# A two-layer cross-attention and mixture-of-experts kernel: every engine's calls put in another order

**Trace summary.** The page is one execution under the profiler, slowest core; times in us unless marked ns, Lnnn a source line. Parts: engine busy times, 40 slices in busy tenths (PEclk is TensorE's granted clock), DMA queues, the critical chain, the costliest instruction groups (busy, mean ns, idle before and its releaser), DMA issues.

```text
span 368.6 us, 8707 instructions
## 1 busy us (share of the span) xinstructions
PE 301.0 (82%) x3436; PEld 223.2 (61%) x3441; DVE 286.4 (78%) x659; ACT 182.5 (50%) x343; POOL 200.9 (54%) x218
## 2 busy tenths in 40 slices
PE   3597797889978996969975998996978878977870
PEld 2294576776857785867764985885634654653420
DVE  4379667997898576897779679739799999998571
ACT  3133414345965476564675466675363544561431
POOL 6274427662574358532776512787578635943515
PEclk9759698999998999889999599999899899999995
DMA  7993596050506101000110000120100000000000
GB/s 189 247 357 85 161 268 177 0 147 3 148 2 166 44 16 44 16 17 14 45 30 16 2 16 15 24 66 30 44 15 3 2 28 2 2 29 2 0 28 31
DMA packets 29756, 23.34 MB, mean 63 GB/s; under 512 B 2741, under 2 KB 27155, under 8 KB 29715
## 3 DMA queue, kind: packets, MB, share of 16 engines
q1 hardware_dynamic: 28691, 20.68, 19.8%
q0 software_dynamic: 1024, 2.10, 2.3%
HBM read 19.63 MB, written 3.15 MB: 62 GB/s over the span
## 4 chain that ended last, share of the span: by engine, by line
DVE 37%; PE 20%; issue 18%; POOL 15%; SPq 4%; ACT 2%; DMA 2%; POOLq 0%; DVEq 0%; ACTq 0%
DVE SC L1657 7%; POOL shared L496 6%; PE PB L1099 5%; POOL SC L445 5%; DVE mx L1659 4%; DVE acc L1887 3%; DVE f_xn L1605 3%; DVE a_xn L1605 3%; DVE rc L1664 3%; PE SP L1080 3%; SPq L234 2%; PE EBK L1200 2%; PE SP L1061 2%; PE HBK L1251 1%; DVE X L1855 1%
## 5 line engine op out<-in xcount | busy, mean ns | idle before, releaser
L445 POOL TENSOR_TENSOR SC<-SC,mx 128x1232 f32<-128x1232 f32 x32 | 72.0, 2250 | 94.1 <-DVE mx L1659 94.0
L683 ACT COPY PT<-SP 128x512 f32<-128x512 f32 (+1 forms) x96 | 44.2, 525 | 25.8 <-PE SP L1080 24.5
L675 ACT ACTIVATE SC<-SC 128x1232 f32<-128x1232 f32 x32 | 39.4, 1233 | 26.8 <-POOL SC L445 26.6
L1080 PE MATMUL SP<-ident,SC 128*128 128x128 f32 x320 | 44.9, 288 | 9.4 <-ACT SC L675 4.9
L1080 PEld LDWEIGHTS SP<-ident,SC 128*128 128x128 f32 x320 | 38.4, 149 | 17.1 <-ACT SC L675 9.0
L1659 DVE TENSOR_REDUCE mx<-SC 128x16 f32<-128x1232 f32 x32 | 46.0, 1436 | 1.1
L496 POOL DMA_INDIRECT shared<-slab,rows x32 | 32.8, 1025 | 14.6 <-issue 8.6
L1664 DVE RECIPROCAL rc<-PB 128x128 f32<-128x128 f32 x32 | 30.4, 949 | 7.8 <-PE PB L1099 7.7
L1186 PE MATMUL HBK<-ein,wi_s 128*128 128x128 f32 x256 | 36.1, 285 | 0.0
L1099 PE MATMUL PB<-PT,VB 128*32 128x128 f32 x768 | 30.9, 299 | 5.6 <-DVE X L1676 4.2
L1061 PE MATMUL SP<-KB,qT 32*128 32x308 f32 x256 | 28.6, 496 | 7.5 <-ACT PT L683 3.8
(11 more groups left out here) (188 smaller groups left out, 562.9 us busy)
## 6 DMA issues: line engine op xcount, KB each, us to landing
BI<-in_fside_Bx16xSxS SPq DMA_DIRECT2D x8, 1232.0 KB, 7.0
wi_s<-in_L_ffn_wi SPq DMA_DIRECT2D x1, 2048.0 KB, 9.2
slab<-W SPq DMA_DIRECT2D x16, 128.0 KB, 1.7
X<-in_x SPq DMA_DIRECT2D x4, 256.0 KB, 4.1
out<-acc SPq DMA_DIRECT2D x3, 256.0 KB, 2.1
MI<-in_mask_BxSxS_ik SPq DMA_DIRECT2D x8, 77.0 KB, 5.1
ew_s<-in_L_ffn_expert_w SPq DMA_DIRECT2D x1, 512.0 KB, 4.9
shared<-slab,rows POOLq DMA_INDIRECT x32, 2.6
```

The lines of the kernel that those rows point to most:

```text
L445: g.tensor_tensor(S4, S4, m4, ALU.subtract).then_inc(s["shifted"], 1)
L675: sc.activation(S3, S3, ACT.Exp).then_inc(s["probs"], 1)
L683: sc.copy(PT[:, c0:c1, :].rearrange("p c t -> p (c t)"), SP[:, n, 0:(c1 - c0) * P]).then_inc(s["PTs"], 1)
L1080: last = te.transpose(SP[:, n, (c - c0) * P:(c - c0 + 1) * P], SC[i % 2][:, c * P:(c + 1) * P], ident[:])
```

**Timings so far.**

| | before |
|---|---|
| time, median of 3 (lowest to highest) | 371.63 us (368.54 to 372.71) |
| the profiled execution's own time | 370.42 us |
| its span in the trace | 368.6 us |
| TensorE busy | 301.0 us (82%) |
| VectorE busy | 286.4 us (78%) |
| GpSimd busy | 200.9 us (54%) |
| ScalarE busy | 182.5 us (50%) |
| mean granted TensorE clock | 0.917 of full speed |
| chain that ended last | VectorE 37%, TensorE 20%, issue 18%, GpSimd 15%, the rest 10% |

**Task.**

```python
x = x + attention_0(layernorm(x), ctx, bias=fside, mask)        # softmax over 77 keys, 16 heads
x = x + moe_0(layernorm(x), w_router, wi, wo)                   # 8 experts, top 2, capacity 64, gelu
x = x + attention_1(layernorm(x), ctx, bias=attn_mask, pad)
x = x + moe_1(layernorm(x), gate_w, gate_b, expert_w, expert_b) # 10 gates, 8 linear experts, top 2
```

**Patch.** No function changes and no instruction is added, removed or resized: all lists of calls stand in another order, and the list of SyncE interleaves its last bias load with the first stores of expert results. The order comes from a search over the lists with a model of the engines, and that model now has VectorE wait while GpSimd runs an instruction with two tensor operands. The diff has over 1,400 lines; these are the parts that matter.

```diff
@@ sync: the last load of a bias now stands behind the stores of run 0's expert results
-            for a in range(2, B):
-                for g in range(2):
-                    load_mask(a, g)
-                    load_bias(a, g)
...
+            load_bias(3, 0)
+            load_mask(3, 1)
+            keep(0, 0)
+            keep(0, 1)
+            keep(0, 2)
+            keep(0, 3)
+            load_bias(3, 1)
...
@@ vector, the start
             a_norm(0, 0)
-            spread_bv()
             scale_q(0, 0)
             softmax_max(0, 0, 0)
+            softmax_max(0, 1, 0)
             a_stats(1, 0)
-            softmax_max(0, 1, 0)
-            add_bias(0)
+            spread_bv()
             mask_values(0)
             a_norm(1, 0)
+            a_stats(2, 0)
+            softmax_max(0, 2, 0)
+            add_bias(0)
             add_bias(1)
-            a_stats(2, 0)
             invert(0, 0)
-            softmax_max(0, 2, 0)
             normalise(0, 0)
-            a_norm(2, 0)
-            a_stats(3, 0)
             add_residual(0, 0, 0)
...
@@ vector, run 6
-            softmax_max(6, 2, 1)
-            invert(6, 0)
+            softmax_max(6, 3, 1)
+            invert(6, 1)
             weigh_expert(4, 3, 0)
+            weigh_expert(4, 3, 1)
             gate_logits(5)
-            normalise(6, 0)
-            a_norm(7, 1)
+            normalise(6, 1)
             logit_max(5)
-            add_residual(6, 0, 1)
             logit_less(5)
-            softmax_max(6, 3, 1)
...
@@ gpsimd
             f_rstd(0)
-            block_keys(1, 1, "k_kb1")
-            block_keys(3, 0, "k_kb")
+            split_x(0)
             residual_bias(1, 0)
+            mask_out(2, 0)
             shift(1, 2)
-            pad_bias()
-            split_x(0)
-            mask_out(2, 0)
+            shift(1, 3)
             mask_out(2, 1)
-            shift(1, 3)
...
@@ tensor: experts of run 0 stand later against the attention tiles
-            up(0, 6)
-            down(0, 2)
-            up(0, 7)
-            positions(1)
-            weigh_values(2, 1)
-            down(0, 3)
             turn(2, 2, 0)
             turn(2, 2, 1)
+            down(0, 2)
             query(3, 0)
+            positions(1)
             project(2, 1, 0)
-            dispatch(1, 0)
             weigh_values(2, 2)
             turn(2, 3, 0)
             turn(2, 3, 1)
-            dispatch(1, 1)
+            up(0, 6)
             project(2, 2, 0)
             attn_scores(3, 0, 0)
+            weigh_values(2, 3)
+            up(0, 7)
```

More of the change, by code:

```diff
@@ L311, in store @@
                              acc[:].rearrange("p (g r) d -> p g r d", g=2)).then_inc(s["st_out"], 16)
[L313 to L317, removed]
+            load_mask(2, 0)
+            load_bias(2, 0)
+            load_mask(2, 1)
+            load_bias(2, 1)
+            load_mask(3, 0)
+            load_bias(3, 0)
[5 more added lines that the diff above has]
+            load_bias(3, 1)
+            keep(1, 0)
+            keep(1, 1)
+            keep(1, 2)
+            keep(1, 3)
+            keep(2, 0)
+            keep(2, 1)
+            keep(2, 2)
+            keep(2, 3)
+            keep(3, 0)
+            keep(3, 1)
+            keep(3, 2)
+            keep(3, 3)
+            store(0)
+            store(1)
+            store(2)
             for g in range(2):
@@ L542, in _ @@
             f_rstd(1)
+            block_keys(1, 1, "k_kb1")
+            block_keys(3, 0, "k_kb")
             split_x(1)
+            residual_bias(2, 0)
+            shift(2, 2)
+            shift(2, 3)
+            pad_bias()
             mask_attn(4)
-            shift(2, 2)
-            residual_bias(2, 0)
-            shift(2, 3)
             mask_out(3, 0)
             mask_out(3, 1)
+            shift(3, 0)
+            shift(3, 1)
+            residual_bias(3, 0)
+            f_rstd(2)
             gather(0, 0)
             gather(0, 1)
-            shift(3, 0)
             gather(0, 2)
             gather(0, 3)
[L555 to L559, removed]
             split_x(2)
             shift(3, 2)
+            add_choices(0)
             shift(3, 3)
+            a_rstd(4)
             gather(1, 0)
+            shift(4, 0)
+            shift(4, 1)
             gather(1, 1)
+            f_rstd(3)
+            residual_bias(4, 1)
             gather(1, 2)
             gather(1, 3)
-            shift(4, 0)
+            split_x(3)
             add_choices(1)
[L569 to L572, removed]
             shift(4, 2)
             shift(4, 3)
-            split_x(3)
+            block_keys(2, 1, "k_kb1")
+            a_rstd(5)
+            gather(2, 0)
+            gather(2, 1)
             mask_attn(5)
+            gather(2, 2)
+            gather(2, 3)
             shift(5, 0)
@@ L579, in _ @@
             f_rstd(4)
[L580 to L585, removed]
             add_choices(2)
             residual_bias(5, 1)
+            block_keys(3, 1, "k_kb1")
             a_rstd(6)
+            shift(5, 2)
+            shift(5, 3)
             mask_attn(6)
-            shift(5, 3)
             gather(3, 0)
@@ L593, in _ @@
             gather(3, 2)
+            gather(3, 3)
             shift(6, 0)
-            gather(3, 3)
+            add_choices(3)
             shift(6, 1)
             f_rstd(5)
-            add_choices(3)
+            residual_bias(6, 1)
+            a_rstd(7)
+            shift(6, 2)
             sum_experts(4, 0)
             sum_experts(4, 1)
-            a_rstd(7)
             sum_experts(4, 2)
-            residual_bias(6, 1)
-            shift(6, 2)
+            shift(6, 3)
             mask_attn(7)
-            block_keys(3, 1, "k_kb1")
-            shift(6, 3)
             sum_experts(4, 3)
             shift(7, 0)
+            shift(7, 1)
             sum_experts(5, 0)
-            shift(7, 1)
             residual_bias(7, 1)
             f_rstd(6)
-            shift(7, 2)
             sum_experts(5, 1)
             sum_experts(5, 2)
+            shift(7, 2)
+            sum_experts(5, 3)
             shift(7, 3)
-            sum_experts(5, 3)
             f_rstd(7)
@@ L767, in _ @@
             copy_PT(1, 3, 0)
+            copy_PT(1, 3, 1)
             copy_ein(0, 0)
-            copy_PT(1, 3, 1)
             copy_ein(0, 1)
             gelu(0, 0)
+            softmax_exp(2, 0)
             gelu(0, 1)
-            softmax_exp(2, 0)
-            gelu(0, 2)
             copy_PT(2, 0, 0)
             copy_PT(2, 0, 1)
+            softmax_exp(2, 1)
+            gelu(0, 2)
+            f_xTcopy(1)
             gelu(0, 3)
-            softmax_exp(2, 1)
+            copy_PT(2, 1, 0)
             copy_eo(0, 0)
-            f_xTcopy(1)
+            copy_PT(2, 1, 1)
+            route_exp("m_route", ROUTE0, 2, "m_exp", NE, 1)
+            softmax_exp(2, 2)
             gelu(0, 4)
-            copy_PT(2, 1, 0)
-            route_exp("m_route", ROUTE0, 2, "m_exp", NE, 1)
-            copy_PT(2, 1, 1)
             gelu(0, 5)
             copy_eo(0, 1)
-            gelu(0, 6)
             a_xTcopy(3)
[L789 to L793, removed]
             copy_PT(2, 2, 0)
             copy_PT(2, 2, 1)
+            copy_eo(0, 2)
+            softmax_exp(2, 3)
             copy_PT(2, 3, 0)
+            copy_PT(2, 3, 1)
+            gelu(0, 6)
+            gelu(0, 7)
+            softmax_exp(3, 0)
+            copy_eo(0, 3)
+            copy_PT(3, 0, 0)
+            copy_PT(3, 0, 1)
             copy_ein(1, 0)
-            copy_PT(2, 3, 1)
+            softmax_exp(3, 1)
             copy_ein(1, 1)
@@ L829, in _ @@
             a_xTcopy(4)
-            softmax_exp(3, 3)
-            gelu(2, 0)
+            copy_eo(1, 2)
+            gelu(1, 6)
+            gelu(1, 7)
             copy_PT(3, 3, 0)
             copy_PT(3, 3, 1)
[L834 to L839, removed]
+            copy_eo(1, 3)
             softmax_exp(4, 0)
-            weigh_choices(1, 3)
-            copy_eo(2, 0)
+            copy_ein(2, 0)
+            copy_ein(2, 1)
             copy_PT(4, 0, 0)
@@ L845, in _ @@
             softmax_exp(4, 1)
-            gelu(2, 4)
-            copy_eo(2, 1)
+            gelu(2, 0)
             copy_PT(4, 1, 0)
             copy_PT(4, 1, 1)
+            weigh_choices(1, 0)
+            gelu(2, 1)
+            weigh_choices(1, 1)
+            weigh_choices(1, 2)
+            f_xTcopy(3)
+            gelu(2, 2)
+            gelu(2, 3)
+            weigh_choices(1, 3)
+            copy_eo(2, 0)
+            gelu(2, 4)
             gelu(2, 5)
-            f_xTcopy(3)
+            softmax_exp(4, 2)
+            route_exp("m_route", ROUTE0, 2, "m_exp", NE, 3)
+            softmax_exp(4, 3)
+            copy_eo(2, 1)
             gelu(2, 6)
[L853 to L857, removed]
             copy_PT(4, 2, 0)
@@ L883, in _ @@
             weigh_choices(2, 3)
+            f_xTcopy(4)
+            copy_eo(3, 1)
+            gelu(3, 4)
+            gelu(3, 5)
+            copy_PT(5, 1, 0)
```

(227 more changed lines are left out.)

364 lines of the change are left out of this document (165 added, 199 removed).

**Outcome.** New time over old: 0.9717, so faster.

| | before | after |
|---|---|---|
| time, median of 10 runs | 370.31 us (365.57 to 372.71) | 357.56 us (355.52 to 360.04) |
| ratio | | 0.9717, 95% interval 0.9672 to 0.9763 |
| the profiled execution's own time | 370.42 us | 355.80 us |
| its span | 368.6 us | 354.0 us |
| VectorE busy | 286.4 us | 263.5 us |

A forecast was written before the change was run, and what follows sets the result against it. VectorE, busy 78% of the span with 37% of the chain that ended last, was taken to set the end most. 4 us from holds plus 3 us from the start gave 7 us, from 371.6 to 364.5 us, range 355.5 to 372.5 us.

The forecast's parts named there:

- VectorE's holds under GpSimd: VectorE instructions stretched while GpSimd runs a shift; the change removes no instruction, so it can only remove waits and held time.
- the norms carry 16.5 us of holds: VectorE's 64 layer-norm instructions took 36.8 us; unheld, sixteen groups of 1.27 us would be 20.3 us.
- the new order would avoid a third: Of the layer norms' 16.5 us of holds on VectorE, the new order avoids a third, 5.5 us.
- the small routing instructions: On VectorE, their avoided holds were to give as much again as the norms' 5.5 us.
- only 37% of the held time lies on the path: VectorE holds 37% of the chain that ended last, so 37% of the 11 us, 4 us, lies on it.
- The term of 4 us: Gain from VectorE's avoided holds, norms and routing together: 37% of 11 us.
- the start gives 3 us: Bias copy and batch 1 statistics move behind two score tiles: 1 us of a 4.73 us wait plus 2.16 us return.
- The way to the other side: Strict lists make an engine stand before late calls in eight runs, 1 us each: about 376 us; slower by over 1%, 0.14.

**Why the time fell, and where the prediction was right and wrong.**

The main cause is VectorE's held time in the layer norms. A held instruction is one whose own duration is stretched while GpSimd runs an instruction of its own. In the old order the 64 layer-norm instructions of VectorE ran mostly while GpSimd ran two-tensor instructions, and took 36.8 us; in the new one they took 20.6 us. When these instructions alone were replaced, in the old order, by a reduce of the same width that isn't held (mean and deviation left out), the kernel took 352.3 us, 4.3% less than before. The same replacement in the new order was worth only 0.7%. The difference, 3.6% or 13 us, is an estimate of what the norm's holds cost the old order and not the new one. It takes the reduce's shorter form to be worth the same in both orders; that form accounts for about 4 of the 23.1 us by which the norms fell in the old order, and if all 4 us counted there, 12 of the 15.9 us would be left for the holds and at least 9 us for those that the new order avoids. The measured gain is 10.5 us. With these holds gone the two orders are equal within their intervals (0.957 and 0.965 of before), so the rest of the reordering gave no gain that can be seen. That goes for the routing instructions' holds and for the four activation table loads (5.1 us of ScalarE) that the new order saves, too: the old order with the reduce had 15.7 us more of VectorE's time and all its 25 table loads, and wasn't slower.

The prediction went point by point as follows.

- That VectorE's holds under GpSimd are the thing to gain from, and that the time falls: right. It forecast 7 us, from 371.6 to 364.5 us, with a range from 355.5 us; the ratio gives 10.5 us, and the measured 357.6 us lie in the range. Its terms were less good than its sum, as the next points show.
- That the norms carry 16.5 us of holds: near. It took the first norm's 1.27 us as that of four unheld instructions "with GpSimd quiet", but GpSimd ran four instructions there (6.17 to 7.43 us). Later norms took 1.11 us, so the holds were 36.8 - 16 x 1.11 = 19.0 us. And it supposed that the new order would avoid a third; it avoided 16.2 us, all but 2.8 us.
- That the small routing instructions would give as much again as the norms' third, 5.5 us: near in size, all other VectorE instructions together lost 22.9 - 16.2 = 6.7 us (the routing more than that, as the additions of the mixtures grew by 2.2 us). It gave this time the same share of the path as that of the norms; with the norms free no gain from it was to be seen.
- That only 37% of the held time lies on the path, because VectorE holds 37% of the chain that ended last: this is the step that failed most. The share of an engine says nothing of one group of its instructions. The same chain, by line, gave the layer norms 3.3% and 3.1% of the span, 23.6 of their 36.8 us, and among its pieces in order of time are held norms in nearly full length:

```profile
26.09 3.09 DVE a_xn L1605 x4
...
34.24 2.98 DVE a_xn L1605 x4
...
197.19 3.04 DVE f_xn L1605 x4
```

  Replacing the norms by the reduce in the old order shortened them by 36.8 - 13.7 = 23.1 us, VectorE's busy time by 15.9 us (other instructions were then held for longer) and the kernel by 15.9 us. The term of 4 us, of which the norms were half, measures 9 to 13 us for the norms alone, which is 57 to 82% of the 16.2 us that they lost.
- That the start gives 3 us: wrong. With only the bias copies and the statistics of batch 1 moved behind the first two score tiles, the ratio to before was 0.9995 (0.9948 to 1.0042). The second tile came 5.4 us earlier and the third only 0.7 us. That is in the old order, with its held norms.
- The way to the other side, that calls placed late make an engine stand, is real but small here. VectorE is idle 8.3 us longer in after, with new waits of 8.5 us for gathered rows and 6.8 us for a query, and this is why 22.9 us less busy time gave only 14.6 us less span in the profiled executions. How steep such a loss can be is seen in a trial in which 11 norms of the new order were moved behind the next score tile: with the reduce in both, so without any hold in the norms, the kernel took 385.5 us against 356.0 us.

The two errors, too little held time avoided and too little of it on the path, against a start that gave nothing, left the sum 3.5 us short. The 3 us of the start, which weren't there, made up for part of what the other terms lacked, and that the time lies in the range is in part luck.

The page "SBUF — State Buffer" of the Trainium skill, section "Who interferes with whom", states that VectorE and GpSimd share one pair of ports as an exclusive lock, that whichever starts first keeps it for its whole instruction, that `tensor_scalar` can enter a mode that needs it and that a `tensor_reduce` on trn2 never contends. The traces agree, as far as durations can show it: the 64 tensor_scalar of before took up to 2299 ns, and the 64 reduces at their places in the list at most 288 ns.

The granted clock is a rival for part of the gain. The profiled executions differ by 0.030, but in after's 12 recorded runs the median was 0.933 and in 15 runs of before that were measured beside the experiments 0.929. Over after's runs the time fell by about 85 us per unit of clock; by that slope the 0.004 are worth 0.3 us, and the higher clock of the kernel with the reduce in the old order (0.946) 1.4 us of its 15.9 us. Both are estimates: over the 15 runs of before (0.908 to 0.941) the time didn't fall with the clock.

**What to carry to other kernels.**

Compare each VectorE group's mean with its shortest instruction of the same shape: where the mean is far above it, look at what GpSimd ran at that time, and read from the chain by line, not by engine, how much of it is on the path. Put SBUF-to-SBUF instructions of VectorE where GpSimd waits anyway, but never later than another engine's list needs them; or write them in a form that isn't held, which here was worth more than a new order of all lists (4.3% against 2.8%), though that form left the arithmetic out. A lead at the start was worth nothing here while the third tile came only 0.7 us earlier.

**What the runs showed of the hardware.**

- A `tensor_reduce` over an axis of length one moved 128x128 float32 numbers from SBUF to SBUF in 275 ns (median), where the `tensor_scalar` took 340 ns; four in a row took 0.85 us against 1.11 us unheld. None of the 64 took over 288 ns beside the shifts.
- With the norms no longer held in the old order, VectorE's other instructions were held for some 7 us more: the norms lost 23.1 us and the engine 15.9 us.
- Holds come one instruction at a time: of four norm instructions in a row it was mostly one that waited for the shift (up to 2299 ns), while the median of the 32 of the attention stayed the same (340 ns in before, 341 ns in after). The median hides what the mean shows.
- One norm held for 2.4 us let a shift of GpSimd start 3.1 us later (0.9 us of it were there before), through the order of the two lists. Behind it TensorE's granted clock was 0.50 for 10 us, where it was 1.00 with the reduce.
